# Five entries moved within the program order of three engines: two raw-weight loads, a rounded copy of v, a centring of x, and four square roots

## The diff under test

Five entries change place; no instruction is added or taken away, and none changes in size.

- The load of raw chunk 1 is issued before that of the next context keys, not after it. The same with chunk 15.
- In the last period, ScalarE and VectorE split the transposed probabilities of the period's first sequence (`pt`) before the period's second v tile (`v`), not after it.
- `center(1, 1)` on ScalarE stands after `round_w(11)` and `oT_high(5, 1)`, not before them.
- The last four square roots (`deviations(10, NT)`) stand inside the first `tile(1, 0)`, after its `silu` and `center` and before `silu(1, 1, 0)`, not after the tile.

```diff
             load_w(0)
             load_k(0, 1)
             load_v(0, 1)
+            load_w(1)
             load_k(1, 0)
-            load_w(1)
             load_v(1, 0)
...
             load_v(6, 0)
+            load_w(15)
             load_k(6, 1)
-            load_w(15)
             load_v(6, 1)
...
@@ scalar, even(s)
-                v(first_tile(s) + 1)
-                pt(g, 0)
                 if s < SUPER - 1:
+                    v(first_tile(s) + 1)
+                    pt(g, 0)
                     x_hi(g + 2, 0)
                     x_hi(g + 2, 1)
                 else:
+                    pt(g, 0)
+                    v(first_tile(s) + 1)
                     act.wait_ge(wo_in, 16)
...
-            def tile(i, u, more=True):
+            def tile(i, u, more=True, roots=()):
                 silu(i, u, 1)
                 silu(i, u, 2)
                 if more:
                     center(i + 2, u)
+                if roots:
+                    deviations(*roots)
                 if u == 0:
                     silu(i, 1, 0)
...
             oT_high(5, 0)
-            center(1, 1)
             round_w(11)
             oT_high(5, 1)
+            center(1, 1)
             sign_w(11)
...
-            tile(1, 0)
-            deviations(10, NT)
+            tile(1, 0, roots=(10, NT))
...
@@ vector, even(s)
-                v(first_tile(s) + 1)
-                pt(g, 0)
+                if s < SUPER - 1:
+                    v(first_tile(s) + 1)
+                    pt(g, 0)
+                else:
+                    pt(g, 0)
+                    v(first_tile(s) + 1)
                 rowmaxima(g, 1)
```

## What the kernel has to compute

```python
def act_quant(x):
    scale = 127.0 / jnp.clip(jnp.max(jnp.abs(x), axis=-1, keepdims=True), EPS)
    return jnp.clip(jnp.round(x * scale), -128.0, 127.0) / scale

def weight_quant(w):
    scale = 1.0 / jnp.clip(jnp.mean(jnp.abs(w)), EPS)
    return jnp.clip(jnp.round(w * scale), -1.0, 1.0) / scale

def bitlinear(x, w):
    return jnp.einsum('bsd,hd->bsh', act_quant(x), weight_quant(w))

# _L0_xattn_ref: k, v are the context with k_new = LN(x) wk, v_new = LN(x) wv appended
#   out = softmax(q k^T * scale) v ; return out wo
# _L0_ffn_ref: h = silu(bitlinear(x, w1)) * bitlinear(x, w3) ; return bitlinear(h, w2)
x = x + jnp.tanh(g_xattn[0]) * _L0_xattn_ref(_layernorm(x, axis=-1), mask, ctx, ctx, wq, wk, wv, wo)
x = x + jnp.tanh(g_ffn[0]) * _L0_ffn_ref(_layernorm(x, axis=-1), w1, w2, w3)
```

## Baseline

| | |
|---|---|
| time, median of 3 runs | 387.74 us (385.59 to 389.24) |
| profiled execution: its time / its span | 387.83 / 385.6 us |
| TensorE matmul (PE) busy | 374.5 us, 97% of the span |
| VectorE (DVE) busy | 234.7 us, 61% |
| ScalarE (ACT) busy | 214.7 us, 56% |
| GpSimd (POOL) busy | 212.3 us, 55% |
| granted TensorE clock | 9 tenths or more in all 40 slices |
| share of PE in the chain that ended last | 70% |

### One profiled run, no edit

How to read it: one execution, slowest core, us unless ns; L and a number is a source line. 1 busy time by engine, 2 the same in 40 slices (tenths; PEclk the granted TensorE clock), 3 DMA queues, 4 the chain that set the end, 5 groups by cost and what they waited for, 6 DMA issues and landing times.

```text
span 385.6 us, 5786 instructions
## 1 busy us (share of the span) xinstructions
PE 374.5 (97%) x1903; PEld 276.3 (72%) x1903; DVE 234.7 (61%) x500; ACT 214.7 (56%) x346; POOL 212.3 (55%) x155
## 2 busy tenths in 40 slices
PE   7899899999999999999999999999999999999996
PEld 6798677898878898778887778887564444444453
DVE  4684656354762533543114525486999798989885
ACT  3545456325582438695458665574554774564653
POOL 4359989890699964699836790002222244244221
PEclk9999999999999999999999999999999999999999
DMA  7973887856588762775765577677023335645532
GB/s 198 340 249 110 294 287 242 263 187 225 151 280 260 235 217 84 217 251 183 255 209 209 184 284 260 207 243 252 9 41 76 80 79 115 107 92 115 122 93 83
DMA packets 44414, 71.23 MB, mean 185 GB/s; under 512 B 27364, under 2 KB 27620, under 8 KB 44132
## 3 DMA queue, kind: packets, MB, share of 16 engines
q1 hardware_dynamic: 42340, 67.22, 57.1%
q10 hardware_dynamic: 2048, 3.67, 2.6%
HBM read 57.38 MB, written 7.34 MB: 168 GB/s over the span
## 4 chain that ended last, share of the span: by engine, by line
PE 70%; POOL 8%; DVE 8%; DMA 6%; ACT 5%; issue 2%; SPq 0%; POOLq 0%; DVEq 0%
PE bank L1308 60%; PE bank L1581 6%; DMA ffn_raw<-wffn 3%; POOL v_lo L487 3%; POOL kT_lo L471 2%; DMA wraw<-wqT 2%; PE bank L1321 1%; POOL v_hi L485 1%; POOL kT_hi L469 1%; PE bank L1423 1%; PE bank L1404 1%; DVE v_self_lo L974 1%; DVE hid L1170 1%; ACT ffn_raw L626 1%; DMA xb<-x 1%
## 5 line engine op out<-in xcount | busy, mean ns | idle before, releaser
L1308 PE MATMUL bank<-ffn_ternary,xqT 128*128 128x512 bf16 (+1 forms) x336 | 69.0, 361 | 0.7 <-DVE hid L1170 0.6
L1308 PEld LDWEIGHTS bank<-ffn_ternary,xqT 128*128 128x128 bf16 x336 | 32.3, 98 | 36.8 <-issue 3.8
L487 POOL TENSOR_TENSOR v_lo<-vraw,v_hi 125x1536 fp32r<-125x1536 f32 x16 | 56.3, 3516 | 1.3
L517 POOL TENSOR_SCALAR hq<-hid 128x768 bf16<-128x768 f32 (+1 forms) x26 | 19.9, 780 | 59.5 <-ACT hid L819 59.5
L471 POOL TENSOR_TENSOR kT_lo<-kraw,kT_hi 128x1500 fp32r<-128x1500 f32 x16 | 51.2, 3199 | 1.3
L813 ACT ACTIVATE hid<-bank,xdq 128x512 f32<-128x512 f32 (+1 forms) x42 | 26.0, 643 | 31.7 <-PE bank L1308 31.4
L469 POOL TENSOR_SCALAR kT_hi<-kraw 128x1500 fp32r<-128x1500 f32 x16 | 23.2, 1449 | 28.9 <-PE bank L1308 25.2
L974 DVE TENSOR_TENSOR v_self_lo<-bank,v_self_hi 128x512 fp32r<-128x512 f32 (+6 forms) x28 | 17.9, 679 | 28.2 <-ACT v_self_hi L590 28.2
L485 POOL TENSOR_SCALAR v_hi<-vraw 125x1536 fp32r<-125x1536 f32 x16 | 23.8, 1486 | 18.7 <-PE bank L1308 10.0
L1581 PE MATMUL bank<-ffn_ternary_down,hqT 128*128 128x512 bf16 x143 | 33.1, 379 | 0.0
L506 POOL TENSOR_SCALAR xc<-xc,xmul 128x512 f32<-128x512 f32 x14 | 9.8, 697 | 41.7 <-DVE xmul L1164 41.7
(11 more groups left out here) (173 smaller groups left out, 923.6 us busy)
## 6 DMA issues: line engine op xcount, KB each, us to landing
ffn_raw<-wffn SPq DMA_DIRECT2D x24, 704.0 KB, 4.9
vraw<-ctx SPq DMA_DIRECT2D x16, 768.0 KB, 4.6
kraw<-ctxT SPq DMA_DIRECT2D x16, 750.0 KB, 5.3
o_dram<-ob ACTq DMA_DIRECT2D x16, 224.0 KB, 4.4
ot<-o_dram SPq DMA_DIRECT2D x14, 256.0 KB, 3.7
x<-x SPq DMA_DIRECT2D x7, 512.0 KB, 5.0
out<-yb SPq DMA_DIRECT2D x13, 256.0 KB, 2.4
xb<-x SPq DMA_DIRECT2D x14, 224.0 KB, 4.2
```

Source lines behind the costliest of these rows:

```text
L487: eng.tensor_tensor(vv[LO][0:CK, u, :, :], vraw[0:CK, :, :], fr(vv[HI][0:CK, u, :, :]), ALU.subtract).then_inc(v_split[u], 1)
L517: eng.tensor_scalar(hq[:, u, a], hid[:, u, a], -MAGIC, 1.0, ALU.add, ALU.mult).then_inc(hq_ok[u], 1)
L1308: ins = nc.tensor.matmul(dst, a, b, start=(n == 0), stop=(n == len(pairs) - 1))
```

## Forecast, written ahead of the run

TensorE, busy 97% of the span, was taken to bound the kernel; five pauses of 1.4, 0.7, 0.4, 1.3 and 0.8 us, or 4.6, less new waits gave 4.1: 387.74 - 4.1 = 383.6 us, range 381.9 to 386.4 us.

## On the chip

Change in run time: -1.1%.

| | before | changed |
|---|---|---|
| median, 6 runs each | 386.21 us (385.51 to 389.24) | 382.44 us (381.68 to 383.31) |
| profiled execution: its time / its span | 387.83 / 385.6 us | 383.31 / 381.0 us |

The ratio of changed to before is 0.9886, 95% interval 0.9863 to 0.9908: 3.77 us by the medians, 1.1% faster. The three runs of before that the prediction started from had a median of 387.74 us; with three more it is 386.21 us.

A forecast was written before the change was run, and what follows sets the result against it.

The forecast's parts named there:

- Only pauses of TensorE can be won, and there are five.: Whole kernel: TensorE is busy 97% of the span, so only its five pauses, ending at 45.88 to 311.66 us, count.
- Chunk 1 is loaded sooner and the pause goes, 1.4 us.: Pause before 45.88 us: raw chunk 1, issued before the keys, lands some 3 us earlier; about 1.4 us by starts.
- Chunk 15 goes out sooner, and the pause at 190 us goes, 0.7 us.: Pause before 190.47 us: chunk 15 goes out about 1 us earlier, not sharing its flight with keys; about 0.7 us.
- The split of the probabilities, 0.4 us.: Pause before 211.99 us: probabilities are split about 1.2 us sooner, closing the pause; about 0.4 us by starts.
- The centring no longer holds up the copy of the transposed output, 1.3 us.: Pause before 270.86 us: oT_high(5, 1) no longer stands behind a centring that waits 3.51 us for GpSimd; about 1.3 us.
- The roots fit into 2.91 us in which ScalarE waits, 0.8 us.: Pause before 311.66 us: roots and table loads, about 2.9 us, fill ScalarE's wait at 298.47 us; about 0.8 us.
- The sum, 4.1 us, and the time, 383.6 us.: Whole kernel: five pauses, 4.6 us by starts, less a little for new waits, give 4.1 us off 387.74 us.
- The other side, 389 us: Early chunks crowd context loads; GpSimd gets values and keys 1 to 2 us later, scores wait: 389 us; slower: 0.02.

## Afterwards

### Why the prediction was right in kind and wrong in one term and in its level

The main cause of the 3.77 us, by the traces: TensorE bounds the kernel, and three pauses of it, before 211.99, before 270.86 and from 307 us on, closed for 0.47 + 1.31 + 1.19 = 2.97 us, because ScalarE (for the probabilities VectorE, too) does what TensorE needs before work that nobody waits for yet. A fourth, at 190 us, gave 0.78 us between the two traces. The first, at 45.88 us, gave nothing on balance: 1.44 us gained, 1.64 us lost again.

1. *Only pauses of TensorE can be won, and there are five.* Right. Each move, done without the others (those of chunk 15 and of the probabilities as a pair), closed the pause that it was meant for. The four kernels with the moves done apart have ratios of 0.9986, 0.9973, 0.9975 and 0.9982; their product is 0.9916, just outside the interval of the whole, 0.9886 (0.9863 to 0.9908). Each of the four is uncertain by 0.0015 to 0.0022, so the times do not show whether the parts add up, and two of the four intervals hold 1. The sizes of the single pauses rest on the traces.

2. *Chunk 1 is loaded sooner and the pause goes, 1.4 us.* This is the step that failed: the pause went (1.44 us), and 15 to 20 us later all of it was lost again. With chunk 1 alone moved the kernel took 386.00 us, 0.9986 (0.9968 to 1.0003) of before. TensorE, 1.4 us ahead, next needed two things that were not 1.4 us sooner. One is GpSimd's split of the keys: in the trace before, the split ended 0.05 us before the scores that need it, and the only idle time in GpSimd's chain from 27 to 61 us was a wait of 1.46 us for TensorE, which the closed pause used up. The other is an exponential that ScalarE reaches only after statistics of x rows, whose load stands behind the keys. With chunk 1 alone moved, the scores stood 1.01 us for GpSimd, after GpSimd had stood 1.21 us for keys loaded behind the early chunk; in the changed kernel the exponential was late (1.18 us). With the x rows loaded ahead of the keys as well, that wait went and one of 1.11 us for GpSimd's split stood in its place; with 2.2 us of GpSimd's splitting left out on top, this went, too, and TensorE kept 1.15 us more. The forecast priced a pause by its length. It did not set that against the slack of the next producers, and it left the delay of the keys behind the early load, which it had named, out of the sum. Even the length was that of one execution: three kernels with chunk 1 in its old place gained 0.3 to 0.5 us on the trace of before at this pause. The other four moves without this one were not run, so whether it costs or gives a little within the whole is open.

3. *Chunk 15 goes out sooner, and the pause at 190 us goes, 0.7 us.* The mechanism was right (landing 4.1 us after the issue instead of 7.2), the size was that of one execution. With chunk 15 left in its place the load took 7.2, 7.0, 6.3 and 6.2 us in four traces, and only the two longer ones made TensorE stop. Over many runs the move is worth less than the 0.78 us of the two traces; how much less was not measured.

4. *The split of the probabilities, 0.4 us.* Right: 0.47 us, in the changed kernel and with only this and chunk 15 moved (385.39 us, 0.9973).

5. *The centring no longer holds up the copy of the transposed output, 1.3 us.* Right: 1.31 us, and 1.3 us with it alone (385.66 us, 0.9975).

6. *The roots fit into 2.91 us in which ScalarE waits, 0.8 us.* The fit was right to the hundredth: two table loads of 1.28 us, the root of 0.30 us, and the silu behind them starts with no wait left over. The size was too small: 1.19 us, and 1.20 us with the roots alone (385.68 us, 0.9982). The pause at 311.66 us gave 0.86 us, nearly as forecast; 0.33 us more lay one and two tile pairs later, where the rows showed no idle time. The Trainium skill, on the page "ScalarE: Activation LUTs", section "What ACT_TABLE_LOAD costs", gives 1283 ns for a load, and about 1380 ns of drain on top for each switch. The trace agrees with the first (1.28 us) and shows nothing of the second: the load starts 0.01 us after the root ends, and the silu 0.02 us after the load.

7. *The sum, 4.1 us, and the time, 383.6 us.* The gain was 3.77 us: by the traces the first term (1.4 us forecast, 0.2 us lost) is offset in part by the larger last one (0.4 us more) and by the 0.5 us that the forecast had taken off for new waits. That the sum came out close is luck: one term was wrong by 1.6 us. The time was 382.44 us; of the 1.2 us between, the gain would have made it 0.3 us too low and the level of before, 387.74 us from three runs where six have 386.21 us, made it 1.5 us too high. The change as 1.1% of the time came out as forecast; the absolute time carried the error of the starting level.

8. *The other side, 389 us: early chunks crowd the loads of keys and values, GpSimd, almost without idle time until 190 us, gets them 1 to 2 us later and the scores wait; its 9.9 us of waiting for TensorE at 206 us takes up much of that.* The mechanism happened behind chunk 1, and it was set aside for a wrong reason. The keys issued behind the early chunk 1 landed after 5.9 to 6.2 us in three of the four kernels that have it and after 4.9 us in the changed kernel, against 4.0 to 4.5 us in the four without it; GpSimd stood 1.0 to 1.2 us for them in those three. In the two of these that do GpSimd's work in full, TensorE then lost 0.9 to 1.0 us at the scores near 60 us, so the wait at 206 us came far too late to help. GpSimd was not without idle time until 190 us, either: in the trace before it stood 8.8 us for TensorE up to 96 us. But from 27 us to these scores it had only the 1.46 us. The 389 us did not come about, since the loss was about as large as the pause that closed. Behind chunk 15 GpSimd stood 0.3 to 0.6 us and TensorE lost nothing: there GpSimd has slack.

### What to carry to other kernels

When one engine bounds the kernel, list its pauses, and beside each the slack of the next thing that it will need from every other engine, up to the next place where those engines wait for it: a pause is worth no more than the smallest slack. Where such a producer itself waits for the bounding engine, that wait is slack, too, but it can be spent only once. When a load is moved ahead, ask what it does to the loads behind it, at the next place that needs them. A square root, a centring or a table load that nobody waits for belongs in the stretch in which its in-order engine idles, not between two steps that the bounding engine needs. A pause at the end of a load is to be read in more than one execution before it is priced.

### What the runs showed that was not expected

- The first loads differ by a microsecond between executions. Ahead of any changed entry, at 26 us, TensorE was 0.4 to 1.2 us sooner in all seven other traces than in the one of before. At 10 us all eight still agree within 0.2 us; then the second half of the query weights, for one, landed at 11.0 us in the trace of before and at 9.8 to 10.7 us in the others. In comparing two traces, the step at the start has to be taken off before a change is credited.
- At the place of chunk 15 a load of 704 KB took 6.2 to 7.2 us behind another of 750 KB issued 0.4 us ahead of it, and 4.0 to 4.4 us when issued 0.6 us ahead of it instead; the keys then took 5.3 to 5.6 us instead of 4.4 to 4.5 us. At the place of chunk 1, issued 3.3 to 3.9 us ahead of the keys, it took 5.3 to 7.3 us, no less than the 5.3 to 5.9 us behind them.
